# Unread fp32 matmuls on PE in the two waits for the rows of the maxima

**Profiler page.** How to read it: one execution, slowest core, us unless ns; L and a number is a source line. 1 busy time by engine, 2 the same in 40 slices (tenths; PEclk the granted TensorE clock), 3 DMA queues, 4 the chain that set the end, 5 groups by cost and what they waited for, 6 DMA issues and landing times. The chain is left out here.

```text
span 580.2 us, 11339 instructions; the slowest of 8 cores (570.2 to 580.2 us)
## 1 busy us (share of the span) xinstructions
PE 513.8 (89%) x4124; PEld 235.1 (41%) x4124; DVE 397.0 (68%) x959; ACT 368.7 (64%) x653; POOL 108.8 (19%) x126
## 2 busy tenths in 40 slices
PE   2788999999999999985787878799899999989898
PEld 2553334343333434462333444133333333334377
DVE  2547778989889833244989885986599988982030
ACT  2541078978879869640466758135599978977922
POOL 6200020100690010052454446000000000010010
PEclk9997589999889989997889998657699989999999
DMA  7057653306100003427012313140010000000000
GB/s 206 20 131 101 92 156 56 58 1 190 72 1 2 1 16 104 109 54 110 26 36 48 58 30 77 12 147 0 11 38 2 2 2 3 1 2 1 2 19 18
DMA packets 29962, 29.23 MB, mean 50 GB/s; under 512 B 5056, under 2 KB 26545, under 8 KB 29905
## 3 DMA queue, kind: packets, MB, share of 16 engines
q1 hardware_dynamic: 29621, 28.52, 21.9%
q10 hardware_dynamic: 288, 0.00, 0.0%
HBM read 21.71 MB, written 6.42 MB: 48 GB/s over the span
## 5 line engine op out<-in xcount | busy, mean ns | idle before, releaser
L1357 ACT ACTIVATE probs<-psum,score_scale 128x512 f32<-128x512 f32 (+1 forms) x416 | 252.5, 695 | 64.9 <-PE psum L1539 63.4
L1157 DVE TENSOR_REDUCE part_max<-psum 128x1 f32<-128x401 f32 (+1 forms) x512 | 257.1, 564 | 40.2 <-PE psum L1585 39.5
L1616 PE MATMUL psum<-probs,values_ctx 128*17 128x256 f32 (+1 forms) x1664 | 138.7, 409 | 4.1 <-ACT o_sum L1391 3.0
L1585 PE MATMUL psum<-keys_cross,queries 48*128 48x401 f16 (+1 forms) x256 | 81.8, 380 | 5.5 <-DVE part_max L1157 4.3
L1585 PE MATMUL psum<-keys_l,queries 48*128 48x401 f16 (+1 forms) x256 | 78.2, 371 | 5.5 <-DVE part_max L1157 3.2
L1539 PE MATMUL psum<-queries,keys_cross 50*128 50x256 f16 (+1 forms) x416 | 54.6, 292 | 4.6 <-ACT probs L1357 3.3
L1539 PE MATMUL psum<-queries,keys_l 50*128 50x256 f16 (+1 forms) x416 | 52.7, 285 | 0.7 <-ACT probs L1357 0.3
L1585 PEld LDWEIGHTS psum<-keys_cross,queries 48*128 48x128 f16 x256 | 22.6, 97 | 68.0 <-DVE part_max L1157 44.7
L1616 PEld LDWEIGHTS psum<-probs,values_ctx 128*17 128x17 f32 (+1 forms) x1664 | 28.6, 96 | 52.9 <-issue 46.0
L1155 DVE CUSTOM_DVE_ANT_0 junk<-psum,masks 128x512 bf16<-128x512 f32 x64 | 41.5, 681 | 10.5 <-PE psum L1589 10.2
L1585 PEld LDWEIGHTS psum<-keys_l,queries 48*128 48x128 f16 x256 | 22.1, 96 | 65.0 <-DVE part_max L1157 45.7
(11 more groups left out here) (153 smaller groups left out, 567.9 us busy)
## 6 DMA issues: line engine op xcount, KB each, us to landing
keys_cross<-k_parts_cross SPq DMA_DIRECT2D x12, 200.1 KB, 4.8
masks<-in_L_xattn_fc_w SPq DMA_DIRECT2D x2, 1024.0 KB, 6.6
keys_cross<-in_ctx_T SPq DMA_DIRECT2D x2, 800.5 KB, 7.7
probs<-in_ctx SPq DMA_DIRECT2D x3, 512.0 KB, 8.3
queries<-q_parts_self SPq DMA_DIRECT2D x24, 64.0 KB, 2.4
keys_self<-k_parts_self SPq DMA_DIRECT2D x12, 128.0 KB, 5.3
k_parts_L<-mask_parts SPq DMA_DIRECT2D x6, 200.5 KB, 5.0
k_parts_cross<-keys_self SPq DMA_DIRECT2D x6, 200.5 KB, 3.0
```

Of the source, the lines that this page charges most:

```text
L1157: op = nc.vector.tensor_reduce(dst, bank(use)[:, 0:cw], AX.X, ALU.max)
L1357: nc.scalar.activation(weights_of(c), bank(use)[0:r], ACT.Exp, scale=score_scale[0:r, SC[one.st]:SC[one.st] + 1]).then_inc(use.read[0], 1)
L1585: nc.tensor.matmul(bank(use)[:, 0:cw], queries_h[e * PW:e * PW + KP, unit.slot, b, qt * P:(qt + 1) * P], keys(st)[e * PW:e * PW + KP, unit ...
L1616: last = nc.tensor.matmul(o_ps[32 * j:32 * j + VH, part * HQ:(part + 1) * HQ], values(st)[0:r, unit.g, t, one.head(j), :], probs[0:r, of.n ...
```

**Old kernel.**

| what | value |
|---|---|
| time, median of 3 runs | 581.91 us (580.32 to 584.61) |
| the profiled execution: its own time | 581.98 us |
| its span, slowest core (4) | 580.2 us |
| spans of the eight cores | 570.2 to 580.2 us |
| mean granted PE clock, core by core | 0.903 to 0.925, core 4 lowest |
| PE busy | 513.8 us (89%), 4124 instructions |
| DVE busy | 397.0 us (68%) |
| ACT busy | 368.7 us (64%) |

**Task.**

```python
q, k, v = xn @ wq.T, kvn @ wk.T, kvn @ wv.T          # L0: 16 heads of 16
attn = softmax(einsum('bshd,bkhd->bhsk', q, k) * scale)
x = xn + einsum('bhsk,bkhd->bshd', attn, v) @ wo.T + bo
...
h = layernorm(x, attn_ln_w, attn_ln_b);  x = x + mha(h, h, ..., mask=mask)    # self, 512 keys
h = layernorm(x, cross_ln_w, cross_ln_b); x = x + mha(h, xa, ..., mask=None)  # cross, 1601 keys
h = layernorm(x, mlp_ln_w, mlp_ln_b);    x = x + (gelu_exact(h @ fc1_w.T + fc1_b) @ fc2_w.T + fc2_b)
```

**Modification.** Ahead of each piece of the maxima in the slots `soon`, and three times ahead of the wait of the "max" jobs of passes 0 and 16, PE multiplies the 128x128 identity with 256 columns of hT, both fp32, into the bank that the next real matmul overwrites. Nobody reads the product. That is 9 + 3 matmuls at L0 and 12 + 3 at cross.

```diff
@@ timeline()
     near(1, 5).smalls.append(Job("total", CROSS))
+    for slot in soon:
+        slot.warm = True
...
     soon = [gap(), gap(), gap()]
+    for slot in soon:
+        slot.warm = True
     steps(PASSES[16:24])
@@ the program of PE
+                def keep_busy(b):
+                    nc.tensor.matmul(b[:, 0:HQ], ident[:, :], hT[:, 0, 0, :], start=True, stop=True)
+
-                def make_maxima(some):
+                def make_maxima(some, warm=False):
...
                         if use.before:
                             pe.wait_ge(*use.before)
+                        if warm:
+                            keep_busy(bank(use))
                         if st is not SELF:
...
                     if job.kind == "max":
+                        if job.of in (PASSES[0], PASSES[16]):
+                            for _ in range(3):
+                                keep_busy(b)
                         pe.wait_ge(*ready_at[job.of.n])
...
-                        make_maxima(slot.maxima)
+                        make_maxima(slot.maxima, slot.warm)
```

More of the change, by code:

```diff
@@ L198, in __init__ @@
         self.gelu, self.loads, self.hats = None, [], []
-        self.norm_x, self.bias, self.start_x, self.bounds = False, False, False, False
+        self.norm_x, self.bias, self.start_x, self.bounds, self.warm = False, False, False, False, False
     def jobs(self):
```

**Effect.** The edit cost 2.6% of the run time.

| | before | after |
|---|---|---|
| median (4 runs each, same chip) | 582.51 us | 597.63 us |
| ratio to before, 95% interval | | 1.0261 (1.0186 to 1.0336) |
| span of the profiled execution, slowest core | 580.2 us | 593.9 us |
| spans of the eight cores | 570.2 to 580.2 us | 577.8 to 593.9 us |
| PE busy | 513.8 us | 528.3 us |

The kernel is slower by 2.6%, about 15 us. The forecast was 588 us.

A forecast was written before the change was run, and what follows sets the result against it. The prediction took the added matmuls to occupy PE in order, with attention queued behind them: two waits +14 us, less 7.5 us from attention at full clock, gives +6.5 us, so 588 us, range 579 to 595 us.

The forecast's parts named there:

- the second wait: Wait before the second (cross) attention: claimed to grow from 7 to 14 us (+7) through the added matmuls.
- the first wait: Wait before the first attention (L0): claimed to grow from about 6 to 13 us (+7) through the added matmuls.
- some 8 us of dense work: In both waits: PE's clock was taken to rise after this long, as the first attention suggested.
- The piece's own price: PE in both waits: about a third of a microsecond a piece, about 1.4 us with its added matmul, at half clock.
- What came back: Attention at full clock: about 5.5 us less in the second, about 2 us in the first, 7.5 us in the sum.
- the forecast gain: Start of the first attention (L0): 6 us at half clock, worth about 2 us with its value matmuls.
- The sum: Whole kernel: +14 - 7.5 = +6.5 us, nearly all on the path.
- The rival that had the time on the faster side: Clock up within 3 us, staying up through second attention: waits +9, 12 us back, about 578 us; faster by over 1%: 0.12.

**Why the prediction was wrong.**

The direction was right (588 us, slower by 1%), the size was not: the kernel took 597.63 us against 582.51 us, a ratio of 1.0261 (1.0186 to 1.0336), outside the range of 579 to 595 us.

**The main cause.** In the second wait each of twelve pieces of the maxima got an fp32 matmul of 128x256 ahead of it, in the same in-order engine. At half clock such a pair takes PE 1.59 us, where DVE asks for a piece every 0.49 us. Twelve times 1.1 us makes 13.2 us, and the three ahead of the "max" job add 1 us: the stretch from the last scores of self attention to the first of cross grew from 20.4 us to 34.9 us on four cores. On the other four the clock rose, a pair took 0.91 us, and the stretch was 27 us. With all of the change taken out of the first wait and kept in the second the kernel took 593.19 us, against 582.99 us for the kernel before on the same chip, a ratio of 1.0193 (1.008 to 1.0305), and with only the three matmuls ahead of each "max" job it took 583.95 us, a ratio of 1.0012 (0.9975 to 1.0048): the pieces' matmuls in the second wait are most of the loss.

**The step that failed.** The prediction let the clock rise after some 8 us of dense work, so that the second wait would grow by 7 us. The 8 us were read from one core of the kernel before, where the clock rose 5.7 us behind the first scores of L0; over its eight cores it rose 1.3 to 12.2 us behind them. Where the clock did rise in the second wait, the wait grew by 6.4 to 7.1 us, as forecast. On half of the cores it never rose within the wait, which grew by 14.5 us: PE was busy without a break from 380 to 412 us at a granted clock of 0.50, the lower of its two levels (1.2 of 2.4 GHz). Being busy is not what tells the two apart. With the change in the second wait alone and its twelve fp32 matmuls moved into one run the clock rose on eight cores of eight and the wait was 27.1 to 27.7 us. With the three in a row left out and the twelve still spread, it rose on none within the wait, which was 33.9 us. The Trainium skill, TensorE: Matmul & The Clock Gate, section "What's actually happening", says that the default state is throttled and activity releases the throttle. The run of fifteen agrees, with a rise 1.0 to 2.2 us behind the "max" matmul. The 32 us of unbroken busy rows at 0.50 show that busy rows in a trace did not foretell a rise here.

**The piece's own price was too small.** The prediction took a piece as about a third of a microsecond at half clock and a pair as 1.4 us. The piece takes 0.44 us from its start to the next, the pair 1.59 us. So the piece accounts for 0.1 us of what was missing, and the fp32 matmul for another 0.1 us: it took 1.15 us from start to start between the pieces, not 1.03. For the piece an estimate can be made from the kernel in which each unread matmul was a bf16 one of 128x128. There a matmul of 128 columns took 0.22 us from start to start and a piece of 401 columns 0.44 us, so 273 columns cost 0.22 us, 0.81 ns each. By that the columns of a piece take 0.32 us, and the 0.12 us left are about its weight load of 0.10 us, which then is not hidden. The Trainium skill, TensorE: Matmul & The Clock Gate, section "LDWEIGHTS (loading the stationary operand)", has the time of a load go by its columns and not its rows. As to rows the trace comes near: at half clock a load of 128 rows of bf16 took 106 ns and one of 48 rows of f16 100 ns, both of 128 columns. As to columns it does not agree: the load of the "max" matmul, 128 rows and 16 columns, took 86 ns.

So even the cheapest filler cost time. With each unread matmul made a bf16 one of 128x128 both waits still grew by 2.0 to 2.2 us, and the kernel took 590.12 us against 582.99 us, a ratio of 1.0114 (1.0043 to 1.0186).

**What came back: near in size, wrong in mechanism.** The prediction counted 7.5 us, 5.5 us of them in the second attention, as its start would run at full clock. The scores of cross shortened from 161.9 to 157.4 us (mean of the cores), by 4.5 us. But the four cores that stayed at half clock in the whole wait, and for 10.4 us of the attention, took 157.3 to 157.4 us, and the four whose clock rose in the wait 156.6 to 158.2 us. So the rise did not give the time back, and that 4.5 us came near 5.5 us is luck. In the kernel before two cores already took 158.0 to 158.1 us, and six 163.1 to 163.2 us. On those six the clock stayed low for the first 15.8 to 16.2 us of the attention, against 11.3 and 11.5 us on the two, and was low again for 6.8 us and for 3.4 us, 91 and 139 us into it. After the change no core had the stretch of 6.8 us. With the change in the first wait alone six cores took 157.8 to 158.0 us, with the second wait as it was. Why these low stretches come or stay away is not shown.

The scores of L0 took 163.2 us before and after, where 2 us less was forecast. The clock was up when that attention began, but on six of eight cores it was low for a while between 129 and 168 us, before the change on one. The two cores without such a stretch took 159.8 and 160.7 us, against 160.2 to 165.5 us on the seven before, so the forecast gain was there and was lost again on the others. Kernels that leave L0 untouched showed such stretches on some cores too, so the runs do not settle whether the change brought them.

**The first wait was mis-sized the other way.** It grew by 5.5 us, not 7: the clock rose at once there, behind two value matmuls and the three new ones in a row, and a pair took 0.90 us. With the change in the first wait alone the kernel took 587.3 us against 582.99 us, a ratio of 1.0032 (0.9986 to 1.0078).

**The slowest core sets the time.** The sum was made for one core. With a wait of 27 or 35 us by core, the slowest of eight nearly always has the long one or another delay on top: the mean span rose by 13.3 us, the median time by 15.1 us. The forecast growth of 7 us for the second wait was that of the lucky cores.

The rival that had the time on the faster side, a clock lifted within 3 us that stays up, came true in its first half only. At the first wait the clock rose 0.8 to 3.7 us behind the first new matmul, and in the second it rose within 3 us on two cores. It did not stay up: six of eight cores were low for a while in L0, and those two were low for 13.7 us in the cross attention.

**What to carry to other kernels.**

Filler on an in-order engine is free only up to the gap that is left at the clock of that moment. Here the gap was 0.49 - 0.44 = 0.05 us a piece, and the filler took 1.15 us. Count the piece from start to start, with its weight load, before adding anything. If unread work is meant to lift the clock, a dense run does more than the same work spread: with all fifteen in one run the clock rose on eight cores of eight, with three in a row and twelve spread on four or five. Even so nothing was won here: with the run of fifteen the wait grew by 7.1 us and the scores of cross gave back 3.8 us. And before time given back is credited to a change, look whether some cores of the kernel before have it already, as two of eight had here.

**What the runs showed of the hardware.**

- PE can be busy in every record for 32 us and keep the granted clock at 0.50. With the same fifteen unread fp32 matmuls in the second wait the clock rose in it on 8 cores of 8 when they stood in one run, and on 5 of 8 when three stood in a row and twelve alternated with 48-row f16 matmuls. With those twelve alternating and none in a row it rose on 0 of 8.
- With three in a row the cores split, 4 of 8 with the whole change and 5 of 8 with the second wait alone, though all ran the same instructions. The seven low cores had 8.2 to 8.3 us from the last fall of the clock to the "max" matmul, the nine others 8.4 to 10.2 us. The split moved a stretch by 7.4 to 8.2 us.
- A lifted clock was lost again soon, with DVE pacing PE in the meantime: within 4 us on seven cores after the three matmuls at the first wait, and from 2.6 us ahead of the first scores of cross to 0.7 us behind them after the run of fifteen. What made it fall was not tested.
- The same attention took 158.0 or 163.2 us by core in the kernel before, with two low stretches of 6.8 and 3.4 us more on the slower cores.
